# Graph network stack: transposed strips of the adjacency come from memory instead of being turned on TensorE

### What does this kernel compute?

```python
h = jnp.maximum(_layernorm(x, axis=-1), 0.0)
x = x + _L0_gnn_ref(h, adj, L0_gnn_U, L0_gnn_w_scale)   # K
h = jnp.maximum(_layernorm(x, axis=-1), 0.0)
x = x + _L1_gnn_ref(h, adj)                             # mean
h = jnp.maximum(_layernorm(x, axis=-1), 0.0)
x = x + _L2_gnn_ref(h, adj, ...)                        # three convolutions
h = jnp.maximum(_layernorm(x, axis=-1), 0.0)
x = x + _L3_gnn_ref(h, adj)                             # messages

# _L0:
Ws = 0.5 * (W + jnp.swapaxes(W, -1, -2))
A = jax.nn.sigmoid(U @ U.T)
K = Ws * A[None, :, :]
deg = jnp.maximum(K.sum(axis=-1), EPS)
d = jax.lax.rsqrt(deg)
K = K * d[:, :, None] * d[:, None, :]
return w_scale * jnp.einsum('bnm,bmc->bnc', K, x)
# _L1: (A + I) @ nodes / rowsum(A + I)
# _L2: H = relu(A @ (X @ Wm.T) + X @ Ws.T + b), three times, the last without relu
# _L3: (A / clip(rowsum(A), 1)) @ x
```

### Which lines change?

The host now passes three arrays in place of one: A in half strips of 128x1024, A transposed in the same half strips, and A transposed in pieces for the fill, each stored so that every partition's data is one run of 4 KB. No strip is turned on TensorE any more. For K, GpSimd adds the plain half strip into the transposed one in place, ScalarE takes the sigmoid in place in PSUM, VectorE multiplies the two with the row sum as accumulated output, and the split into `khi` and `klo`, now on 128x1024 tiles and after the degree is known, carries the scale by the degree; the stationary operand is then only the normed x, made once for each graph. The fill splits a loaded piece directly from SBUF, 128x1024 at a time. The transposed data has a ring of six slots, the plain data one of two. Schedule tables and the orders of waits change with it, and the four stores of a graph move from SyncE's queue to ScalarE's.

The diff is cut: most removed lines are left out, since they stand in the kernel above.

```diff
-T_DEG, T_NORM, T_CONV = 8, 0, 4
-D_SCALE = 2.0 ** -T_DEG
-SUMS, SIMS, SPLITS = 3, 4, 8
-HIGH_LAG, LOW_LAG = 2, 3
-DEGREE_LAG, SCALE_LAG, PROD_LAG = 6, 8, 10
+T_NORM, T_CONV = 0, 4
+D_SCALE = 2.0 ** 7
+T_RING, W_RING, SPLITS = 6, 2, 3
+K_STAT = 3
...
+K_SPAN = (14, 124)
+K_FOLDS = (127, 133, 136, 139)
+K_ROWS = (129, 135, 138, 141)
+K_STATS = (147, 148, 157, 158)
+FILL_AT = 144
+SWAP_AT = 5
+SUM_LEAD = 4
 def k_steps():
-    steps = []
+    steps = [[] for _ in range(64 + SUM_LEAD + 8)]
+    for u in range(32):
+        steps[2 * u].append(("sum", u))
     for q in range(64):
...
+        steps[q + SUM_LEAD].append(("sim", q))
+        steps[q + SUM_LEAD + 1].append(("mul", q))
+    for i in range(16):
+        at = 4 * i + 4 + SUM_LEAD
+        steps[at] += [("deg", i, 0), ("deg", i, 1)]
+        steps[at + 1] += [("deg", i, 2), ("deg", i, 3)]
+        if i == 0:
+            steps[at].append(("kstat",))
+        for h in range(2):
+            steps[at + 2 + h].append(("split", 2 * i + h))
+            steps[at + 4 + h - (i == 15)].insert(0, ("kprod", 2 * i + h))
+    return steps
...
+    for n in range(16):
+        behind[n].append(("fill", 2 + n // 8, n % 8))
+    behind[SWAP_AT].append(("swap",))
...
+    return banks_freed(steps)
+def banks_freed(steps):
+    ordered, users, moved = [], [], set()
+    for s in steps:
+        if s in moved:
+            continue
+        if s[0] == "sim" or is_post(s):
+            last = users[-2] if len(users) >= 2 else None
+            if last is not None and last[0] == "sim" and ("mul", last[1]) not in ordered:
+                ordered.append(("mul", last[1]))
+                moved.add(("mul", last[1]))
+            users.append(s)
+        ordered.append(s)
+    return ordered
...
-        stage = sb("stage", [P, 4, H])
-        tsum = sb("tsum", [P, SUMS, CHUNK])
-        kraw = sb("kraw", [P, SIMS, CHUNK])
-        khi = sb("khi", [P, SPLITS, CHUNK], F16)
-        klo = sb("klo", [P, SPLITS, CHUNK], F16)
-        stat = sb("stat", [P, 3, T, 2 * C], F16)
-        statk = sb("statk", [P, 2, 2 * C], F16)
+        turned = sb("turned", [P, T_RING, H])
+        plain = sb("plain", [P, W_RING, H])
+        khi = sb("khi", [P, SPLITS, H], F16)
+        klo = sb("klo", [P, SPLITS, H], F16)
+        stat = sb("stat", [P, 4, T, 2 * C], F16)
...
+            def free_slot(kb, n, first=False):
+                if n >= T_RING:
+                    last = n - T_RING
+                elif first:
+                    return
+                else:
+                    last, kb = (KH + PIECES - 1 - n) // T_RING * T_RING + n, kb - 1
+                if last < KH:
+                    sp.wait_ge(klo_ready, kb * KH + last + 1)
+                else:
+                    sp.wait_ge(alo_ready, kb * PIECES + last - KH + 1)
+            def load_k(kb, u, first=False):
                 i, h = u // 2, u % 2
...
+                free_slot(kb, u, first)
+                sp.dma_start(turned[:, u % T_RING, :], adjT[kb, i, h])\
+                    .then_inc(turned_loaded[u % T_RING], 16)
+                if u >= W_RING:
+                    sp.wait_ge(tsum_ready, kb * CH + 2 * (u - W_RING + 1))
+                sp.dma_start(plain[:, u % W_RING, :], adj[kb, i, h])\
+                    .then_inc(plain_loaded[u % W_RING], 16)
             def load_a(fb, n):
...
+                c, k = n // (T // 2), n % (T // 2)
+                free_slot(fb, KH + n)
+                sp.dma_start(turned[:, (KH + n) % T_RING, :], fillT[fb, c, k])\
+                    .then_inc(turned_loaded[(KH + n) % T_RING], 16)
...
                 for q in range(CH):
...
+                    u, o = q // 2, (q % 2) * CHUNK
+                    if q % 2 == 0:
+                        pool.wait_ge(summed, kb * KH + u + 1)
+                        pool.wait_ge(turned_loaded[u % T_RING], 16 * (per_slot[u % T_RING] * kb + u // T_RING + 1))
+                    half = turned[:, u % T_RING, o:o + CHUNK]
+                    nc.gpsimd.tensor_tensor(half, half, plain[:, u % W_RING, o:o + CHUNK], ALU.add)\
+                        .then_inc(tsum_ready, 1)
...
                 def xhigh(src, p, c):
                     nc.scalar.activation(stat[:, STAT_SLOT[p], c * TJ:(c + 1) * TJ, 0:C], src, ACT.Copy,
                                          scale=1.0 / LO).then_inc(xhi_ready, 1)
                 for step in steps:
                     name = step[0]
...
+                    if name == "sum":
+                        u = step[1]
+                        rows = plain[:, u % W_RING, :]
+                        act.wait_ge(plain_loaded[u % W_RING], 16 * (KH // W_RING * kb + u // W_RING + 1))
+                        nc.scalar.activation(rows, rows, ACT.Copy,
+                                             accum_out=rsum[:, u // 2, u % 2:u % 2 + 1]).then_inc(summed, 1)
+                    elif name == "sim":
+                        q = step[1]
+                        bank = work[n.use[("logits", q)] % 2]
                         act.wait_ge(logits_ready, kb * CH + q + 1)
-                        nc.scalar.activation(kraw[:, q % SIMS, :], work[n.use[("logits", q)] % 2][:, :], ACT.Sigmoid,
+                        nc.scalar.activation(bank[:, :], bank[:, :], ACT.Sigmoid,
                                              scale=1.0 / U_SCALE ** 2).then_inc(sim_ready, 1)
...
+                    elif name == "kstat":
+                        act.wait_ge(ahead_normed, kb * 3 + 1)
+                        nc.scalar.activation(stat[:, K_STAT, :, 0:C], hk[:, :, :], ACT.Copy,
+                                             scale=1.0 / LO).then_inc(kx_hi, 1)
+                    elif name == "split":
+                        u, i = step[1], step[1] // 2
                         act.wait_ge(deg_ready, kb * T + i + 1)
...
+                        if u >= SPLITS:
+                            act.wait_ge(k_used, kb * KH + u - SPLITS + 1)
+                        nc.scalar.activation(khi[:, u % SPLITS, :], turned[:, u % T_RING, :], ACT.Copy,
+                                             scale=dscale[:, i:i + 1]).then_inc(khi_ready, 1)
                     elif name == "fill":
...
+                        _, c, k = step
+                        f, fb = c * (T // 2) + k, fills[c]
+                        if k == 0 and b is not None:
+                            done = MESSAGES * J + c + 1 if c < 2 else c + 1 - J
+                            act.wait_ge(prod_done, 2 + b * (5 * J) + done)
+                        slot = (KH + f) % T_RING
+                        act.wait_ge(turned_loaded[slot], 16 * (per_slot[slot] * fb + (KH + f) // T_RING + 1))
+                        nc.scalar.activation(ahi[:, 2 * k:2 * k + 2, c * CHUNK:(c + 1) * CHUNK],
+                                             turned[:, slot, :].rearrange("p (t m) -> p t m", t=2), ACT.Copy,
                                              scale=A_SCALE).then_inc(ahi_ready, 1)
+                    elif name == "store":
+                        c = step[2]
+                        act.wait_ge(x_final, b * J + c + 1)
+                        act.dma_start(out_v[b, :, c * TJ:(c + 1) * TJ, :], xn[:, c * TJ:(c + 1) * TJ, :])\
+                            .then_inc(stored, 16)
...
-                        later("degree", nc.vector.tensor_tensor(r, p, r, ALU.mult))
+                        later("degree", nc.vector.tensor_scalar(r, p, r, None, ALU.mult))
                     else:
                         then(nc.vector.tensor_scalar(q, r, r, v, ALU.mult, ALU.mult))
                         then(nc.vector.tensor_scalar(p, q, -D_SCALE / 2, 3 * D_SCALE / 2, ALU.mult, ALU.add))
...
-                    elif name == "kchunk":
+                    elif name == "mul":
                         q, u = step[1], step[1] // 2
...
+                        half = turned[:, u % T_RING, (q % 2) * CHUNK:(q % 2 + 1) * CHUNK]
+                        dve.wait_ge(tsum_ready, kb * CH + q + 1)
+                        dve.wait_ge(sim_ready, kb * CH + q + 1)
+                        nc.vector.scalar_tensor_tensor(half, work[n.use[("logits", q)] % 2][:, :], 1.0, half,
+                                                       ALU.mult, ALU.mult,
+                                                       accum_out=kdeg[:, q // J, q % J:q % J + 1]).then_inc(k_ready, 1)
+                    elif name == "deg":
+                        degree(step[1], step[2])
+                    elif name == "kstat":
+                        dve.wait_ge(kx_hi, kb + 1)
+                        nc.vector.scalar_tensor_tensor(stat[:, K_STAT, :, C:2 * C], stat[:, K_STAT, :, 0:C], -LO,
+                                                       hk[:, :, :], ALU.mult, ALU.add).then_inc(kx_ready, 1)
+                    elif name == "split":
+                        u, i = step[1], step[1] // 2
+                        dve.wait_ge(khi_ready, kb * KH + u + 1)
+                        if u % 2 == 0:
+                            dve.wait_ge(deg_ready, kb * T + i + 1)
```

(82 more changed lines are left out.)

198 lines of the change are left out of this document (23 added, 175 removed).

### What did one profiled run look like?

The page is one execution under the profiler, slowest core; times in us unless marked ns, Lnnn a source line. Parts: engine busy times, 40 slices in busy tenths (PEclk is TensorE's granted clock), DMA queues, the critical chain, the costliest instruction groups (busy, mean ns, idle before and its releaser), DMA issues.

```text
span 2892.8 us, 51421 instructions
## 1 busy us (share of the span) xinstructions
PE 2467.6 (85%) x12328; PEld 1268.3 (44%) x12328; DVE 2126.6 (74%) x4628; ACT 1469.4 (51%) x3298; POOL 1074.3 (37%) x1215
## 2 busy tenths in 40 slices
PE   4776899888988889888897889988899888988999
PEld 2334444354444544345443454435444354444543
DVE  4886777777877778877778677786777777787723
ACT  3664466354663556534565346644466355653411
POOL 4444344253443334333343344424344253443000
PEclk6777999999999999999999999999999999999999
DMA  4556445274552745436444454436455273542500
GB/s 127 175 175 191 146 153 160 87 224 127 161 155 71 229 132 166 141 120 188 146 150 131 142 178 146 154 110 189 133 161 160 74 237 119 159 159 80 176 1 8
DMA packets 474818, 415.22 MB, mean 144 GB/s; under 512 B 48482, under 2 KB 441698, under 8 KB 474466
## 3 DMA queue, kind: packets, MB, share of 16 engines
q1 hardware_dynamic: 474466, 411.32, 45.5%
HBM read 407.08 MB, written 4.19 MB: 142 GB/s over the span
## 4 chain that ended last, share of the span: by engine, by line
PE 54%; DVE 21%; issue 11%; DMA 5%; POOL 4%; ACT 3%; DVEq 1%; SPq 0%; ACTq 0%; POOLq 0%
PE pacc L928 25%; PE kacc L862 9%; PE work L852 8%; DMA stage<-in_adj 5%; PE kacc L878 4%; PE work L845 3%; DVE tsum L714 3%; PE work L907 3%; POOL kraw L436 2%; PE pacc L933 2%; DVE klo L654 2%; PE work L888 1%; DVE stat L789 1%; DVE alo L742 1%; DVE fold L749 1%
## 5 line engine op out<-in xcount | busy, mean ns | idle before, releaser
L436 POOL TENSOR_TENSOR kraw<-tsum,kraw 128x512 f32<-128x512 f32 x512 | 741.0, 1449 | 1165.9 <-DVE tsum L714 1164.8
L928 PE MATMUL pacc<-ahi,stat 128*128 128x512 f16 x2560 | 997.1, 389 | 29.8 <-DVE stat L789 14.2
L928 PE MATMUL pacc<-alo,stat 128*128 128x512 f16 x2560 | 993.6, 388 | 0.0
L714 DVE TENSOR_TENSOR tsum<-work,stage 128x512 f32<-128x512 f32 x512 | 352.3, 688 | 300.4 <-PE work L852 242.6
L852 PE MATMUL work<-ident,stage 128*128 128x128 f32 x2048 | 360.2, 302 | 197.9 <-DVE tsum L714 100.4
L479 ACT ACTIVATE kraw<-work 128x512 f32<-128x512 f32 x512 | 304.8, 595 | 391.7 <-PE work L845 207.7
L654 DVE SCALAR_TENSOR_TENSOR klo<-kraw,khi 128x512 f16<-128x512 f32 x512 | 470.9, 921 | 0.0
L460 ACT ACTIVATE khi<-kraw 128x512 f16<-128x512 f32 x512 | 319.5, 624 | 243.3 <-PE kacc L862 226.7
L507 ACT ACTIVATE ahi<-kacc 128x512 f16<-128x512 f32 x512 | 277.5, 596 | 259.9 <-PE kacc L878 258.3
L742 DVE SCALAR_TENSOR_TENSOR alo<-kacc,ahi 128x512 f16<-128x512 f32 x512 | 325.2, 684 | 113.3 <-ACT ahi L507 109.0
L928 PEld LDWEIGHTS pacc<-ahi,stat 128*128 128x128 f16 x2560 | 255.4, 100 | 313.5 <-issue 93.1
(11 more groups left out here) (109 smaller groups left out, 2206.1 us busy)
## 6 DMA issues: line engine op xcount, KB each, us to landing
stage<-in_adj SPq DMA_DIRECT2D x768, 512.0 KB, 4.6
xk<-in_x SPq DMA_DIRECT2D x8, 512.0 KB, 5.4
out<-xn SPq DMA_DIRECT2D x32, 128.0 KB, 4.0
tsum<-in_L_gnn_U SPq DMA_DIRECT2D x1, 128.0 KB
tsum<-in_L_gnn_Wm SPq DMA_DIRECT2D x3, 16.0 KB
tsum<-in_L_gnn_Ws SPq DMA_DIRECT2D x3, 16.0 KB
bcol<-in_L_gnn_b SPq DMA_DIRECT2D x3, 0.2 KB
tmp<-in_L_gnn_w_scale SPq DMA_DIRECT2D x1, 0.0 KB
```

Source lines behind the costliest of these rows:

```text
L436: nc.gpsimd.tensor_tensor(kraw[:, q % SIMS, :], tsum[:, q % SUMS, :], kraw[:, q % SIMS, :], ALU.mult).then_inc(k_ready, 1)
L714: nc.vector.tensor_tensor(tsum[:, q % SUMS, :], work[n.use[("strip", q)] % 2][:, :], stage[:, 2 + u % 2, o:o + CHUNK], ALU.add).then_inc(t ...
L928: mm = nc.tensor.matmul(bank[:, :], stat[:, STAT_SLOT[p], t, :], part[:, t, c * CHUNK:(c + 1) * CHUNK], start=(t == 0 and k == 0), stop=(t ...
```

### What were the times without the change?

| | before |
|---|---|
| time, median of 3 (lowest to highest) | 2899.53 us (2897.84 to 2902.75) |
| span of the profiled execution | 2892.8 us |
| PE (TensorE) busy | 2467.6 us, 85% |
| DVE (VectorE) busy | 2126.6 us, 74% |
| ACT (ScalarE) busy | 1469.4 us, 51% |
| POOL (GpSimd) busy | 1074.3 us, 37% |
| DMA queue of the loads, share of 16 engines | 45.5%, 411.32 MB in 474466 packets |
| chain that ended last | PE 54%, DVE 21%, issue 11%, DMA 5%, POOL 4%, ACT 3% |

### What was expected?

The prediction took TensorE as the bound, VectorE close behind. Removing 447 us of transposes alone gave about 2,450 us; then VectorE sets the pace, 2,000 us of work at 85% busy: 2,340 us, between 2,200 and 2,530.

### Did it help?

New time over old: 1.083, so slower.

The changed kernel takes 3145.87 us (median of 4, 3128.43 to 3153.6) against 2898.69 us; the ratio is 1.083 (95% interval 1.079 to 1.088): slower by 8.3%, where 2,340 us was forecast.

What follows compares the result with a forecast made beforehand.

Steps and rivals of the forecast that it cites:

- all 447 us of transposes: On TensorE: removing 4,096 fp32 transposes at 109 ns each takes 447 us off the path, alone giving about 2,450 us.
- waits for loads would shrink: Waits for strided loads and for PSUM banks with turned strips were to shrink by some tens of us.
- The price of VectorE: VectorE's busy time, after all its gains and losses, was to fall from 2,127 us to about 2,000.
- The degree step: On VectorE: one degree-chain step goes from tensor-tensor, 974 ns, to tensor-scalar, one of which takes 154 ns: 105 us saved.
- the fill's low part: On VectorE: the fill's low part now reads SBUF twice, at 921 ns instead of 684: up to 121 us more.
- The 921 ns: Time of VectorE's klo, used as the price of the fill's low part reading SBUF twice, instead of 684 ns.
- 85% busy: VectorE sets the pace at 85% busy, where TensorE stood before: 2,000 / 0.85, about 2,340 us.
- The rival that was named: Serial K strip chain holding a PSUM bank: 512 chunks each wait 1.1 us more, about 2,910 us; slower given 0.04.

### Why was the prediction wrong?

**The step that failed: that all 447 us of transposes lay on the path.** It was read from TensorE's share of the chain of waits (54%) and from a stretch with TensorE busy 38.0 of 40 us. With three of every four transposes taken out of the kernel before and all other work kept, 335 us of TensorE's work gave 120 us (2896.4 to 2776.6). It gave most of these 120 us in the K stage: 13.5 us in the third graph (226.3 to 212.8) for the 21 us taken out there (192 transposes at 109 ns), 12.4 in the mean of the seven, and 12.3 in the first K stage (182.4 to 170.1). The other half of the transposes, those of the fill, stood outside the K stage, and with 21 us of them taken out the rest of the third graph's period came out 0.4 us longer (119.4 to 119.8) and that of the seven 2 us shorter in the mean. The stretch with TensorE busy 38.0 of 40 us lay inside a K stage and was taken for the whole kernel.

**What holds the K stage after the change is a round of waits for loads.** In the changed kernel one strip in the first graph takes 12.5 us: VectorE's split frees a slot, one queue issues the transposed load and behind it the plain one, 5.5 us pass until that lands, ScalarE sums it, and only behind the sum, in ScalarE's order, come the sigmoid and the split that frees the next slot. With the plain loads left out the kernel took 2933.1 us, 213 us less, and the first K stage went from 182.5 to 145.6 us. With the same loads in another order of the one queue it took 3286.2 us, 140 us more. In the loop the plain loads cost the K stage 20 us (223.2 to 203.5). By the run with three quarters of the transposes gone, all of them would be worth four thirds of 13.5, about 18 us a graph, an estimate. By these two numbers the K stage lost to the waits for loads what it won by TensorE's relief: it is 223.2 us long in the third graph against 226.3 before. The forecast that waits for loads would shrink was wrong too: ScalarE's row sum waited 17.1 us for its half strip before and 560.2 us after.

**Why it is slower and not the same.** This is the main cause of the measured outcome: nothing was gained in the K stage, and the two stretches behind it grew in each graph, from the last K operation of GpSimd to the K rows from 33.6 to 56.8 us and from there to the next graph's first product from 34.9 to 50.8. With start to K 6.6 and K 3.1 us shorter that is 29.4 us a graph; the seven periods grew by 213 us in all and the head by 23, and the rest of the last graph is 3 shorter, which is the whole loss in the profiled executions (3126.2 - 2892.8 = 233 us). The head's part lies behind its K stage too: from there to the first product it is 74 us instead of 50.

- The first stretch: GpSimd's operation used to be the product, behind the add and the sigmoid; now it is the add, and product, degree and two splits of 1024 columns follow it. From the start of the last one to the start of the last K matmuls it is 30 us instead of 15, and from there to the rows 26.6 instead of 18.6. That this reordering is what made it longer is read from the trace and wasn't isolated. Bringing the folds and rows 2 to 10 product groups forward gave 37 us (3109.1 us) and 5 us of this stretch.
- The second stretch: GpSimd norms the next graph's x there while VectorE splits the fill, now from SBUF on both inputs. GpSimd's small adds of 128x8 take 0.96 us beside it and 0.21 before, and its norms as a whole 45.5 us instead of 34.1. With the low part cut to one column for half the pieces the norms took 34.3 us again, the stretch went from 50.8 to 39.5 us, and the kernel took 3066.4 us, 79 us less. The cut took work off VectorE as well, but VectorE was busy in only 28 of the stretch's 51 us, so contention is likely most of the 11.3 us; a run that keeps VectorE's work and takes away only the contention wasn't made. The other 5 us of the 16 are placement: GpSimd's norms start 4.8 us ahead of the last row instead of 9.5. Placement can move more than that: with the K steps 13 groups later this stretch was 37.6 us, and what it won was lost in the others. The Trainium skill, page "SBUF — State Buffer", section "Who interferes with whom", says that a VectorE instruction with two SBUF inputs contends with a GpSimd instruction that reads SBUF, and that one with at most one SBUF input, outside the two-port modes, doesn't; by that rule the fill before (PSUM and SBUF) was free of it and the fill after isn't, and the trace agrees.

**The price of VectorE was near by offsetting errors, and didn't matter.** Forecast: busy time down to about 2,000 us; measured 1919.6. The degree step moved to the tensor-scalar form took 148 ns instead of 974, as forecast, and the fill's low part took 322.6 us (1303 ns for 1024 columns), not up to 446. The low part for K fell from 470.9 to 377.0 us, which wasn't forecast, and the accumulated output of the product brought a read of its own that the sum left out:

```profile
L714 DVE DVE_READ_ACCUMULATOR turned<-work,turned 128x1 f32 x512 | 41.4, 81 | 0.0
```

The 921 ns that the forecast took for the price of two SBUF inputs were a mean: in the kernel before the 24 instances with no GpSimd instruction beside them took 682 to 693 ns, the 488 others 670 to 1790. The assumption built on the total, that VectorE would then be 85% busy, failed: it is 61% busy. Dividing an engine's work by a share of the span presumes that this engine sets the pace.

**The rival that was named came closest.** It put slower at 2,910 us (its own sum, 2,340 + 563, gives 2,903), by waits of 1.1 us a chunk in a serial K chain. The serial chain is real, but K didn't get longer by it; the chain's length showed at its end, where the next stage waits for its last link. That the rival's number lies nearest is luck in part: its waits were put in the K stage, and the loss is behind it. The rival was given a chance of 0.04, too little for a change that turned the order of four engines round.

**The clock isn't what lengthened the two stretches; in the K stage its cost is open.** The mean granted clock fell from 0.937 to 0.819. TensorE stood idle more: 31% of the span against 15%. From the last K operation to the rows the clock was 0.94 against 0.93 before; from the rows to the next product it was 0.73 against 0.97, with TensorE busy in 19 of the 51 us. In the K stage it was 0.84 against 0.96, and what that costs there no run separates. With four transposes without use before each logits matmul the clock was 0.852 and the kernel took 3248.4 us, slower still; this work didn't restore the clock, so it doesn't price it. Starting the K steps 13 product groups later, as before, gave 3161.8 us, 16 us more: time only moved from one stretch to another.

### What carries over to other kernels?

Before pricing the removal of work on the busiest engine, price it stage by stage, since one engine's work isn't on the path everywhere: here 21 us taken out of one stage gave 13.5 and 21 us taken out of the stretches beside it gave next to nothing. A run that leaves out only the work in question shows this before anything is redesigned. A stretch where the engine's other work is absent tells much already: the first graph's K stage took 182.4 us with TensorE busy in 130 of them, and as long without the transposes, on new waits. When two rings were filled by one in-order queue, each ring's wait held the other's load; and a landing that ScalarE waited for held its sigmoids and splits, which stood behind it. Moving a stage's slow operation from the back of a chain to the front here left the stage as long as it was, and what followed the last piece was longer.

### What did the hardware show?

- GpSimd's 128x8 fp32 add took 0.21 us before and 0.96 us in the changed kernel while VectorE ran splits of 1.3 us with both inputs in SBUF. VectorE's split `klo` of 128x1024 took 1269 to 2065 ns in the changed kernel (1269 to 1286 in the 160 instances with no GpSimd instruction beside them), while its product with one input in PSUM held 669 to 693 ns in all 512 instances.
- Runs of 4 KB a partition in place of 512 bytes and more cut the packets of the load queue from 474466 to 129890 and its share from 45.5% to 36.9%, with 0.6% more for the stores that moved to another queue: in time of 16 engines from 1316 us to 1172. But a 512 KB load landed 3.4 to 4.6 us after its issue, against 4.6 before. The Trainium skill, page "DMA: Bandwidth & Descriptors", section "Specifications", puts the smallest transfer for line rate at 512 bytes; the small gain from longer runs agrees with that.
- The 128x1 tensor-tensor step of the degree chain took a mean of 974 ns in the kernel before and 148 ns as a tensor-scalar operation after. Another 128x1 tensor-tensor step of the same chain, some instructions later, took 159 ns before. This is its row in VectorE's list of groups before:

```profile
L678 DVE TENSOR_TENSOR coef<-tiny 128x1 f32<-128x1 f32 x128 | 20.4, 159 | 4.4
```

The trace before tells them apart. Of the 128 instances of the slow step, 120 ran beside a GpSimd instruction, took 1011 to 1095 ns and ended 12 to 20 ns after it; the 8 others took 158 to 161. The other step never had one beside it. The tensor-scalar form after took 140 to 154 ns in the 91 instances beside a GpSimd instruction and 135 to 153 in the 37 others. So the form matters beside a busy GpSimd, and not without it.
